# Second phase in two stages, with its normalisation on GpSimd

## The edit

The second phase gets two stages in flight: in one pass of the loop the query chunks of tile k, then its output blocks; the transposes and second feed-forward blocks of tile k-1 are put among the query chunks. The orders of ScalarE and VectorE are written out anew, call by call, and PSUM halves are dealt out differently. The tanh side has four buffers in a weight area that is free by then, and the gelu side all four of the old ones. GpSimd now makes the normalised block itself (norm3), in one operation on 1024 columns. Waits that go with the new places are left out below.

```diff
@@ -65,6 +65,8 @@
     nb = [sb(f"nb{i}", 1) for i in range(4)]
     c_mhalf, c_eps6 = sb("c_mhalf", 1), sb("c_eps6", 1)
 
+    Tf = [W2.bitcast(F32)[:, D * i: D * i + D] for i in range(4)]
+
...
@@ -95,16 +97,19 @@
...
 
     def yslot(k):
         return (k + 1) % 3
 
-    QBANK = [PP[0][:, 0:512], PP[0][:, 512:1024], PP[1][:, 0:512], PP[1][:, 512:1024],
-             PP[2][:, 0:512], PP[2][:, 512:1024], PP[0][:, 0:512], PP[0][:, 512:1024]]
-    OPAIR = [PP[1], PP[0], PP[2], PP[1]]
-    FPAIR = [PP[2], PP[1], PP[0], PP[2]]
+    HB = [PP[i // 2][:, 512 * (i % 2): 512 * (i % 2) + 512] for i in range(6)]
+    QHALF = (5, 1, 0, 4, 2, 0, 1, 0)
+    OPAIR = [PP[1], PP[2], PP[1], PP[0]]
+    FPAIR = [PP[2], PP[1], PP[2], PP[0]]
+
+    def qbank(k, c):
+        return HB[c % 6] if k == 0 else HB[QHALF[c]]
 
     def U1BUF(b):
...
@@ -238,10 +243,24 @@
...
+
+        def norm3(b):
+            m, r = mv[2][b % 4], rs[2][b % 4]
+            g.wait_ge(v_s3, b + 1)
+            g.tensor_scalar(out=r[:, 0:1], in0=m[:, 1:2], scalar1=1e-5, scalar2=None, op0=ALU.add)
+            g.tensor_scalar(out=r[:, 2:3], in0=m[:, 0:1], scalar1=-1.0, scalar2=None, op0=ALU.mult)
+            g.drain()
+            g.tensor_tensor(out=r[:, 1:2], in0=r[:, 0:1], in1=c_mhalf, op=ALU.pow)
+            g.drain()
+            if b >= 4:
+                g.wait_ge(p_t3, b - 3)
+            g.tensor_scalar(out=U[b % 4], in0=XR[yslot(b // 4)][:, D * (b % 4): D * (b % 4) + D], scalar1=r[:, 2:3],
+                            scalar2=r[:, 1:2], op0=ALU.add, op1=ALU.mult).then_inc(g_n3, 1)
+
+        g.wait_ge(a_n2, NB)
+        g.wait_ge(p_t2, NB)
         for b in range(NB):
-            if b < 4:
-                g.wait_ge(a_n2, NB)
-            rstd_act(b, v_s3, a_n3, g_r3)
+            norm3(b)
 
     def tensor_program(t):
...
         def o_block(k, q):
             if q == 0:
-                t.wait_ge(v_V, 8 * (k + 1))
...
+            for h in range(2):
+                for c in range(NCH):
+                    if q == 0 and h == 0:
+                        t.wait_ge(v_V, 8 * k + c + 1)
+                    ins = t.matmul(out=OPAIR[q][:, 512 * h: 512 * h + 512],
+                                   lhsT=Vb[k % 2][:, TILE * c + 128 * q: TILE * c + 128 * q + 128],
+                                   rhs=W1[:, D * c + 512 * h: D * c + 512 * h + 512],
+                                   start=(c == 0), stop=(c == NCH - 1))
+            ins.then_inc(p_o, 1)
+
...
-        for c in range(NCH):
-            q_chunk(0, c)
-        for k in range(NT + 1):
-            for q in range(4):
-                if k + 1 < NT:
-                    q_chunk(k + 1, 2 * q)
-                    q_chunk(k + 1, 2 * q + 1)
-                if k >= 1:
-                    u3_transpose(4 * (k - 1) + q)
-            for q in range(4):
-                if k < NT:
-                    o_block(k, q)
-                if k >= 1:
-                    ffn2(k - 1, q)
+        for k in range(NT):
+            q_chunk(k, 0)
+            q_chunk(k, 1)
+            q_chunk(k, 2)
+            if k >= 1:
+                u3_transpose(4 * (k - 1) + 0)
+            q_chunk(k, 3)
+            q_chunk(k, 4)
+            q_chunk(k, 5)
+            if k >= 1:
+                ffn2(k - 1, 0)
+                u3_transpose(4 * (k - 1) + 1)
+            q_chunk(k, 6)
+            if k >= 1:
+                u3_transpose(4 * (k - 1) + 2)
+                ffn2(k - 1, 1)
+            q_chunk(k, 7)
+            if k >= 1:
+                u3_transpose(4 * (k - 1) + 3)
+                ffn2(k - 1, 2)
+                ffn2(k - 1, 3)
+            o_block(k, 0)
+            o_block(k, 1)
+            o_block(k, 2)
+            o_block(k, 3)
+        u3_transpose(NB - 4)
+        for q in range(1, 4):
+            u3_transpose(NB - 4 + q)
+            ffn2(NT - 1, q - 1)
+        ffn2(NT - 1, 3)
...
-        def norm3(b):
-            a.wait_ge(g_r3, b + 1)
-            if b >= 4:
-                a.wait_ge(p_t3, b - 3)
-            a.activation(out=U[b % 4], in_=XR[yslot(b // 4)][:, D * (b % 4): D * (b % 4) + D], func=AF.Identity,
-                         bias=rs[2][b % 4][:, 2:3], scale=rs[2][b % 4][:, 1:2]).then_inc(a_n3, 1)
-
...
-        q_stage(0, None)
-        for k in range(NT + 1):
-            if k + 1 < NT:
-                q_stage(k + 1, 4 * k - 1 if k >= 1 else None)
-            elif k >= 1:
-                norm3(4 * k - 1)
-            for q in range(4):
-                if k < NT:
-                    gelu(k, q)
-                    if q >= 1:
-                        norm3(4 * k + q - 1)
-                if k >= 1:
-                    tanh2(k - 1, q)
+            a.activation(out=Tf[q], in_=Tf[q], func=AF.Tanh).then_inc(a_th2, 1)
...
+        for k in range(NT):
+            q_out(k, 0)
+            q_out(k, 1)
+            q_out(k, 2)
+            q_out(k, 3)
+            den_ln(k, 0)
+            den_ln(k, 1)
+            den_inv(k, 0)
+            den_inv(k, 1)
+            den_ln(k, 2)
+            q_out(k, 4)
+            den_inv(k, 2)
+            den_ln(k, 3)
+            q_out(k, 5)
+            den_inv(k, 3)
+            q_out(k, 6)
+            den_ln(k, 4)
+            den_ln(k, 5)
+            den_inv(k, 4)
+            q_out(k, 7)
+            den_ln(k, 6)
+            den_inv(k, 5)
+            den_ln(k, 7)
+            den_inv(k, 6)
+            den_inv(k, 7)
+            if k >= 1:
+                tanh2(k - 1, 0)
+                tanh2(k - 1, 1)
+            gelu(k, 0)
+            if k >= 1:
+                tanh2(k - 1, 2)
+            gelu(k, 1)
+            if k >= 1:
+                tanh2(k - 1, 3)
+            gelu(k, 2)
+            gelu(k, 3)
+        for q in range(4):
+            tanh2(NT - 1, q)
...
             v.wait_ge(a_th2, b + 1)
-            v.wait_ge(a_n3, b + 1)
-            v.scalar_tensor_tensor(out=yrows(b), in0=Tr[2 * (b % 2) + 1], scalar=0.5, in1=yrows(b),
+            v.wait_ge(g_n3, b + 1)
+            v.scalar_tensor_tensor(out=yrows(b), in0=Tf[b % 4], scalar=0.5, in1=yrows(b),
                                    op0=ALU.mult, op1=ALU.add).then_inc(v_out, 1)
...
-        q_stage(0, None)
-        for k in range(NT + 1):
+        for k in range(NT):
+            q_feature(k, 0)
+            q_feature(k, 1)
+            q_feature(k, 2)
+            if k >= 1:
+                stats3(4 * (k - 1) + 3)
+            attend(k, 0)
+            attend(k, 1)
+            q_feature(k, 3)
+            if k >= 1:
+                u3_out(4 * (k - 1) + 1)
+            q_feature(k, 4)
+            attend(k, 2)
+            if k >= 1:
+                u3_out(4 * (k - 1) + 2)
+                bias_f(k - 1, 0)
+            attend(k, 3)
+            q_feature(k, 5)
+            if k >= 2:
+                resid3(4 * (k - 2) + 2)
+            q_feature(k, 6)
             if k >= 2:
                 resid3(4 * (k - 2) + 3)
-            if k + 1 < NT:
-                q_stage(k + 1, 4 * (k - 1) if k >= 1 else None)
-            else:
-                for q in range(4):
-                    u3_out(4 * (k - 1) + q)
-            for q in range(4):
-                if k < NT:
-                    bias_o(k, q)
-                if k >= 1 and q >= 1:
-                    resid3(4 * (k - 1) + q - 1)
-                if k < NT:
-                    resid2(k, q)
-                if k >= 1:
-                    bias_f(k - 1, q)
-                if k < NT:
-                    stats3(4 * k + q)
+            if k >= 1:
+                u3_out(4 * (k - 1) + 3)
+            attend(k, 4)
+            q_feature(k, 7)
+            attend(k, 5)
+            if k >= 1:
+                bias_f(k - 1, 1)
+            attend(k, 6)
+            attend(k, 7)
+            if k >= 1:
+                bias_f(k - 1, 2)
+                bias_f(k - 1, 3)
+            bias_o(k, 0)
+            if k >= 1:
+                resid3(4 * (k - 1) + 0)
+                resid3(4 * (k - 1) + 1)
+            resid2(k, 0)
+            bias_o(k, 1)
+            stats3(4 * k + 0)
+            bias_o(k, 2)
+            resid2(k, 1)
+            bias_o(k, 3)
+            resid2(k, 2)
+            stats3(4 * k + 1)
+            stats3(4 * k + 2)
+            resid2(k, 3)
+            u3_out(4 * k + 0)
+        resid3(NB - 6)
+        resid3(NB - 5)
+        stats3(NB - 1)
+        u3_out(NB - 3)
+        bias_f(NT - 1, 0)
+        u3_out(NB - 2)
+        u3_out(NB - 1)
+        bias_f(NT - 1, 1)
+        resid3(NB - 4)
+        bias_f(NT - 1, 2)
+        resid3(NB - 3)
+        bias_f(NT - 1, 3)
+        resid3(NB - 2)
         resid3(NB - 1)
```

More of the change, by code:

```diff
@@ L89, in build_program @@
     a_pt, a_m, a_t1, a_th1, a_n2, a_t2, a_kr = (sem(n) for n in ("a_pt", "a_m", "a_t1", "a_th1", "a_n2", "a_t2", "a_kr"))
-    a_q, a_ln, a_w, a_g, a_n3, a_th2 = (sem(n) for n in ("a_q", "a_ln", "a_w", "a_g", "a_n3", "a_th2"))
+    a_q, a_ln, a_w, a_g, a_th2 = (sem(n) for n in ("a_q", "a_ln", "a_w", "a_g", "a_th2"))
     v_pt, v_m = sem("v_pt"), sem("v_m")
```

(109 more changed lines are left out.)

## The program it belongs to

```python
x = x + 0.5 * ffn(layernorm(x))          # ffn: tanh(h @ W @ A1 @ A2 + b)
x = x + attn(layernorm(x))
x = x + 0.5 * ffn(layernorm(x))          # same weights

def attn(x):
    Q, K = elu(x @ Wq + bq) + 1, elu(x @ Wk + bk) + 1
    value = x @ Wv + bv
    KV, Ksum = sum(K * value, axis=1), sum(K, axis=1)      # over a whole sequence
    V = Q * KV / (Q * Ksum + 1e-6)
    return gelu(V @ Wo + bo)
```

## The kernel as it stood

| engine | busy, us | share of the span |
|---|---|---|
| TensorE, matmuls | 1504.9 | 92% |
| VectorE | 1194.0 | 73% |
| ScalarE | 994.0 | 61% |
| GpSimd | 252.1 | 15% |

### One profiled run, no edit

The page is one execution under the profiler, slowest core; times in us unless marked ns, Lnnn a source line. Parts: engine busy times, 40 slices in busy tenths (PEclk is TensorE's granted clock), DMA queues, the critical chain, the costliest instruction groups (busy, mean ns, idle before and its releaser), DMA issues.

```text
span 1627.7 us, 25382 instructions; the slowest of 8 cores (1622.3 to 1627.7 us)
## 1 busy us (share of the span) xinstructions
PE 1504.9 (92%) x7936; PEld 717.3 (44%) x7936; DVE 1194.0 (73%) x2078; ACT 994.0 (61%) x1327; POOL 252.1 (15%) x360
## 2 busy tenths in 40 slices
PE   6969999999999999999997999998989999989986
PEld 2434444544445445444433444444444444444433
DVE  0368878878878788886456877777887787787775
ACT  0245656556556565565486677776667777667732
POOL 4112111111111111110001110111111111111110
PEclk9989999999999999999998999999999999999988
DMA  9983333233322333311560123333132333123212
GB/s 146 198 200 130 130 130 130 90 119 130 97 112 103 130 130 130 130 55 51 207 156 27 52 104 117 116 130 108 74 115 106 117 130 127 63 109 117 79 65 91
DMA packets 36642, 185.16 MB, mean 114 GB/s; under 512 B 3488, under 2 KB 5536, under 8 KB 28320
## 3 DMA queue, kind: packets, MB, share of 16 engines
q1 hardware_dynamic: 27744, 168.88, 28.8%
q0 software_dynamic: 8768, 14.68, 6.3%
HBM read 114.34 MB, written 83.89 MB: 122 GB/s over the span
## 4 chain that ended last, share of the span: by engine, by line
PE 68%; ACT 15%; DVE 7%; issue 5%; DMA 2%; DVEq 1%; POOL 1%; ACTq 0%; POOLq 0%
PE pp L288 36%; PE pp L309 14%; PE pp L281 12%; PE psT L294 5%; ACT rr L558 4%; ACT er L550 3%; ACT rr L551 3%; DMA W<-A 2%; DVE tr L763 2%; ACT tr L587 2%; ACT rr L564 1%; DVE tr L782 1%; PE pp L263 1%; DVE vb L751 1%; ACT L587 1%
## 5 line engine op out<-in xcount | busy, mean ns | idle before, releaser
L288 PE MATMUL pp<-u2f,W 128*128 128x512 bf16 x3072 | 697.0, 381 | 11.5 <-DVE tr L763 6.5
L288 PEld LDWEIGHTS pp<-u2f,W 128*128 128x128 bf16 x3072 | 295.0, 98 | 341.3 <-issue 19.9
L281 PE MATMUL pp<-W,vb 128*128 128x512 bf16 x1024 | 243.3, 393 | 15.4 <-DVE tr L782 13.9
L309 PE MATMUL pp<-Mb,uf 128*128 128x512 bf16 x1024 | 234.2, 383 | 6.8 <-ACT uf L482 6.8
L281 PE MATMUL pp<-Mb,uf 128*128 128x512 bf16 x1024 | 232.6, 381 | 7.7 <-DVE tr L763 7.7
L495 ACT ACTIVATE tr<-tr 128x1024 f32<-128x1024 f32 x64 | 67.6, 1057 | 275.8 <-DVE tr L649 275.7
L294 PE MATMUL psT<-ibf,u 128*128 128x128 bf16 x1536 | 119.4, 222 | 56.0 <-DVE uf L758 44.8
L281 PEld LDWEIGHTS pp<-W,vb 128*128 128x128 bf16 x1024 | 101.8, 101 | 145.3 <-issue 38.6
L281 PEld LDWEIGHTS pp<-Mb,uf 128*128 128x128 bf16 x1024 | 100.1, 98 | 131.1 <-issue 13.1
L309 PEld LDWEIGHTS pp<-Mb,uf 128*128 128x128 bf16 x1024 | 100.8, 99 | 129.1 <-issue 11.3
L294 PEld LDWEIGHTS psT<-ibf,u 128*128 128x128 bf16 x1536 | 102.3, 99 | 103.9 <-issue 64.7
(11 more groups left out here) (64 smaller groups left out, 1738.7 us busy)
## 6 DMA issues: line engine op xcount, KB each, us to landing
xr<-x SPq DMA_DIRECT2D x16, 2048.0 KB, 12.3
y1sp<-xr SPq DMA_DIRECT2D x16, 2048.0 KB, 6.9
xr<-y1sp SPq DMA_DIRECT2D x16, 2048.0 KB, 10.0
out<-xr SPq DMA_DIRECT2D x64, 512.0 KB, 2.7
u2sp<-u2f SPq DMA_DIRECT2D x16, 1024.0 KB, 5.1
u2f<-u2sp SPq DMA_DIRECT2D x16, 1024.0 KB, 12.1
W<-A POOLq DMA_DIRECT2D x16, 256.0 KB, 23.1
W<-Wt POOLq DMA_DIRECT2D x16, 128.0 KB, 19.6
```

The source lines that it names most:

```text
L281: ins = t.matmul(out=pair[:, 512 * h: 512 * h + 512], lhsT=lhs[:, lcols(c): lcols(c) + 128], rhs=rhs[:, D * c + 512 * h: D * c + 512 * h + ...
L288: ins = t.matmul(out=bank, lhsT=w[:, D * d + 128 * c: D * d + 128 * c + 128], rhs=fm[:, TILE * d: TILE * d + TILE], start=(d == 0), stop=( ...
L309: ins = t.matmul(out=F1PAIR(b)[:, 512 * h: 512 * h + 512], lhsT=UF[b % 4][:, 128 * c: 128 * c + 128], rhs=Mb[:, D * c + 512 * h: D * c + 5 ...
```

## On the chip

New time over old: 0.9474, so faster.

The median went from 1627.53 us (with a fourth run of the kernel before) to 1542.56 us; the ratio to the kernel before is 0.9474, with an interval of 0.9455 to 0.9492. The profiled execution has a span of 1539.7 us, 88.0 us less than before. In two of the experiments (the normalisation on GpSimd in the old orders, and the feed-forward blocks behind the chunks) some cores ran at a lower clock than the others in most executions, so the spans of cores 4 to 7, which kept the usual clock in the profiled execution, are given beside their times.

A forecast was written before the change was run, and what follows sets the result against it. The prediction took TensorE with its waits as the bound, 48.0 us a tile falling to 45.2: 45 us saved over 16 tiles, about 17 us more from filling and draining, giving 1565 us, range 1538 to 1602.

The forecast's parts named there:

- Faster, because query chunks are interleaved with feed-forward blocks: Second phase: query chunks interleaved with second feed-forward blocks give the feature chain TensorE work to hide behind; 0.87 chance of faster.
- The kernel before is bound by TensorE with its waits: Steady second phase: 48.0 us a tile, about 43.5 TensorE work; longest wait, transposes for VectorE's copy, 24.4 us in ten tiles.
- The normalisation taken off ScalarE, 5.0 us a tile: Second phase: moving four normalisations of 1.244 us off ScalarE cuts its work from 34.1 to 29 us a tile.
- The feature chain just fits: Between a tile's last output block and the next's first: some 27 us of VectorE work against about 29.5 us of TensorE work.
- GpSimd and VectorE hold each other up for 1 to 2 us a tile: Four 1024-column GpSimd operations a tile wait for VectorE and it for them, some 1 to 2 us; a tile taken as 45.2 us.
- not 45: Steady second phase: predicted saving of 16 x 2.8 = 45 us.
- About 17 us from filling and draining: Start and end of the second phase: about 17 us more saved because the pipeline is one stage shorter.
- 62 us were forecast: Second phase: the predicted saving, 45 us from steady tiles and about 17 us from filling and draining.
- The other side: GpSimd normalisation lasts some 3 us, shutting VectorE out; VectorE needs 50 us a tile, kernel about 1660 us; slower, chance 0.09.
- the feared 12 us a tile: Time per tile for which GpSimd's normalisation, some 3 us each, would shut VectorE out in the slower case.

## Looking back

### Why the prediction was right

*Faster, because query chunks are interleaved with feed-forward blocks, so that TensorE has work while the feature chain runs.* Right, and without it most of the gain is lost: with the feed-forward blocks put back behind the chunks in the new kernel, and one VectorE call moved to suit, 4.5 us a tile came back, and cores 4 to 7, which ran at their usual clock, took 1602 us for 1537, 65 us of the gain. TensorE then ran through the chunks faster than ScalarE empties their PSUM halves, waited 2.85 us a tile for it, and lost 1.7 us more at a lowered clock.

The interleaving is one half of the cause; the other is that the new orders and stages let ScalarE and VectorE work beside each other. In the kernel before, the pitch of 48.4 us was one turn of these two engines, from one table load of ScalarE to the next (1270.81 to 1319.21 us), and in ten tiles neither waited for TensorE: ScalarE formed features while VectorE waited for it, then VectorE did the output and feed-forward rows while ScalarE waited for it. TensorE's 5.2 us a tile of waits and slow clock were what was left over. In the new kernel the feed-forward bias and a part of the residuals stand among the features, VectorE waits for TensorE (58.3 us in eleven tiles), and TensorE loses nothing: 43.2 us a tile for 48.4, busy 99.47% for 91.39%. That the new orders of ScalarE and VectorE are needed is read from these traces. No run has the interleaving with the old orders, and none shows which of the moved calls count.

*The kernel before is bound by TensorE with its waits, the longest that of the transposes for VectorE's copy.* As a description this held, as a cause it did not. With that copy moved ahead, the wait of 2.42 us and the slow stretch of 1.7 us behind it were gone, and the kernel took 1628.46 us, ratio 0.9998: four other waits came to 5.17 us in all. With VectorE's feed-forward bias also put ahead of the residual that waits for gelu, which shortens the turn itself, it took 1618.36 us, 10 us less.

*The normalisation taken off ScalarE, 5.0 us a tile, as a part of the gain.* This had no effect in the new orders: with it back on ScalarE there the kernel took 1544.21 us, against 1542.56 us, with overlapping intervals of the ratio, and the time from a tile's first query chunk to its last attend operation was 28.3 us (1208.73 to 1237.01 us), against 28.2 us (1203.70 to 1231.88 us). With it on GpSimd in the old orders the kernel took 1649.06 us, 1.3% slower than before.

*The feature chain just fits: some 27 us of VectorE work where TensorE has about 29.5 us.* Right: VectorE was busy for 27.1 of the 29.4 us, the last attend ends at 1231.88 us, and the output block that reads it begins at 1233.12 us.

*GpSimd and VectorE hold each other up for 1 to 2 us a tile, so a tile takes 45.2 us.* The mechanism was right and its place wrong: this is the term that was mis-sized. GpSimd's block took from 1.20 to 2.25 us, 1.58 on average, so GpSimd bears most of it. VectorE's two-input operations grew from 746 to 779 ns and from 684 to 731 ns, measured between the new orders without and with GpSimd's normalisation; with eight of each a tile that is 0.6 us, and it falls into VectorE's slack. The pitch came out at TensorE's own work, 43.2 us (put at 43.5), down from 48.4 us (put at 48.0, from the matmuls in a window of 480 us). The steady part saved 80.0 us, and not 45.

*About 17 us from filling and draining, one stage shorter.* Too much: 5.2 us (109.1 to 103.9 us). With one stage less, the first output block stands right behind the first tile's chunks, and TensorE waited 10.5 us there. The row names the load of its weights, which landed at about 840.7 us; but the last attend ended at 841.95 us, so an earlier load alone would have brought little. At the end the second transposes waited 6.9 us for GpSimd. So 62 us were forecast and 85 us came in the second phase: the two errors have opposite signs, so it is partly luck that the time of 1542.6 us lies in the range 1538 to 1602, near its low end.

*The other side: GpSimd's normalisation shuts VectorE out and the kernel is slower.* With the old orders it is what happens, at a fifth of the feared 12 us a tile: VectorE's residual takes 1.83 us for 1.225 us, 2.4 us a tile, and with 1.25 us saved on ScalarE the pitch grows by 1.2 us, the kernel by 18 us on the cores at their usual clock. In the new orders the residual takes 1.21 us.

### What to carry to other kernels

When a kernel with a steady pitch shows one long wait, don't take the wait for the cause. Look first whether the other engines ever wait for the engine that waits. If they don't, they set the pitch among themselves: follow one turn round them, and expect that a wait taken away elsewhere comes back in another place (here 2.42 us went and the ratio was 0.9998). Such a turn gets shorter when engines that took turns work beside each other, and the limiting engine then needs enough independent work beside the chain that it waits for (here 29.4 us beside 28.2 us). Work taken off an engine is worth only what of it stands in that turn, and handing it to another can cost if the two hold each other up; place it beside operations that don't collide. After a pipeline has lost a stage, look at its first and last tile by themselves.

### What the runs showed of the hardware

The same normalisation of 128 x 1024 numbers takes 1.24 us on ScalarE and 1.20 us on GpSimd when nothing holds it up, and VectorE's own operations on 128 x 1024 numbers take 1.20 to 1.23 us, so GpSimd is no slower here. The Trainium skill's page GPSIMD Engine Reference, section Engine selection, says that one-input elementwise work on GpSimd is roughly at line rate, and this agrees.

Not expected was the size of the waiting in both directions: GpSimd's block started beside a two-input VectorE operation and took 2.24 us, 1.04 us more than alone, and a two-input VectorE operation that started beside GpSimd's block took 2.02 us for 1.23.

A lowered clock after a wait (0.50 from 1283.4 to 1286.3 us, the level of 1.2 GHz, after 2.42 us without work) cost 1.7 us a tile and yet did not set the time: with the wait gone the clock over the run rose from about 0.978 to 0.985, and the kernel's time stayed.
